# Powers copied by ScalarE, four ordered sums, and a rearranged drain and end in a fused Mamba-style mixer and FFN

### What does this kernel compute?

```python
def tok(x, log_dt, B_ri, inv_A_real, A_imag, L=512):       # h: (8, 256, 512)
    dtA = (-exp(inv_A_real) + 1j * A_imag) * exp(log_dt)[:, None]
    Ct = B[None] * C / (1 - dtA / 2) * exp(log_dt)[:, None]   # C is x
    dA = (1 + dtA / 2) / (1 - dtA / 2)
    V = dA[:, :, None] ** arange(L)
    return 2 * einsum('chn,hnl->chl', Ct, V).real
def attn(h):                                               # 64 heads of 64, chunks of 64
    gate, h_BC, dt = split(h @ W_in.T)
    hidden, Bm, Cm = split(silu(causal_conv4(h_BC) + conv_b))
    dt = softplus(dt + dt_bias); A = -exp(A_log)
    y = within_chunk_scan(hidden * dt, A * dt, Bm, Cm) + D * hidden
    y = y * silu(gate)
    return (norm_w * y * rsqrt(mean(y * y) + eps)) @ W_out.T
h = tok(x, ...)
h = layernorm(h + attn(h))
h = layernorm(h + (silu(h @ w_gate.T) * (h @ w_up.T)) @ w_down.T)
```

### What does the change do?

The powers that DVE reads out of PSUM are copied there by ACT instead of by DVE, and the squaring reads SBUF. The first sums come in four parts in the order 0, 1, 3, 2, the part that needs POOL's second piece last, and part 0 is transposed at once. Stage loads of tiles 5 and 6 wait for the last sums. Fewer products hold TensorE's clock in the first stage (14 and 3 in place of 16 and 8). Rings `one` and `M` get a third buffer, and from tile 12 on the scan runs two tiles ahead. In the drain the gated result goes to SBUF and its low part and square sums to POOL; the last output products and the mixer sum go by halves. In the FFN's end DVE takes the low parts of the last two tiles, and ScalarE's table load goes behind the last high part.

```diff
-PARTS = ((0, 48), (48, 64), (64, TT))
-TURNS = ((0, 32), (32, 48), (48, 64), (64, TT))
+PARTS = ((0, 32), (32, 48), (48, 64), (64, TT))
+ORDER = (0, 1, 3, 2)
+nth = lambda part: ORDER.index(part) + 1
 OWN = 22
 SPLIT = 12
 PIECES = ((0, 8), (8, SPLIT), (SPLIT, 16), (16, OWN))
 POOL_PIECES = ((OWN, 26), (26, TI))
-POOL_WAIT = 16
-SLOTS = tuple(range(SPLIT)) + tuple(range(OWN, TI)) + tuple(range(SPLIT, OWN))
+SLOTS = tuple(range(SPLIT)) + tuple(range(OWN, OWN + 4)) + tuple(range(SPLIT, OWN - 2)) + tuple(range(OWN + 4, TI)) + (OWN - 2, OWN - 1)
...
+MRING = 3
+AHEAD = 12
...
-        ps = [bank[:, i:i + 2, :] for i in (2, 0, 6)]
-        pt = [bank[:, 4, :], bank[:, 5, :], bank[:, 2, :], bank[:, 3, :]]
+        ps = [bank[:, 2:4, 0:256], bank[:, 2:4, 256:384], bank[:, 2:4, 384:512], bank[:, 6:8, 0:AC]]
+        pt = [bank[:, i, :] for i in (1, 4, 5, 0)]
         own = bank[:, 4:8, :].rearrange("p b n -> p (b n)")
         own_tmp = own[:, 0:2 * OWN * AC // 2].rearrange("p (k n) -> p k n", k=2)
-        own_square, *own_pow = [own[:, 2 * (OWN * AC // 2 + TI * i):2 * (OWN * AC // 2 + TI * (i + 1))].rearrange("p (k i) -> p k i", k=2)
-                                for i in range(POW)]
-        own_square = own_square[:, 0]
+        own_square = own[:, 2 * OWN * AC // 2:2 * OWN * AC // 2 + TI]
+        own_pow = [bank[:, 7, 2 * TI * i:2 * TI * (i + 1)].rearrange("p (k i) -> p k i", k=2) for i in range(7)]
+        own_pow += own_pow[0:1]
...
+        scans = lambda u: [] if u + 1 < 0 else [u + 1] if u < AHEAD else [u + 1, u + 2] if u == AHEAD else [u + 2] if u + 2 < NJ else []
+        in_sbuf = lambda u: u >= LATE - 1
+        y_read = lambda u: fy[:, u % 2] if in_sbuf(u) else y_of(u)
...
             for i in range(1, EARLY):
+                if i == STAGES - 2:
+                    sp.wait_ge(t["mm"], len(PARTS))
                 if i == STAGES:
                     sp.wait_ge(b["pd"], 1)
                 load_weights(i)
...
-            take_high(0)
+
+            for m in range(1, POW):
+                act.wait_ge(t["pw"], m + 1)
+                nc.scalar.activation(own_pow[m - 1], pw[:, m], ACT.Copy).then_inc(t["pc"], 1)
+                if m == VPOW - 1:
+                    take_high(0)
+                if m == VPOW + 2:
+                    take_high(1)
             act.wait_ge(c["par"], 16)
-            for i in (1, 2):
+            take_out_high(1)
+            for i in (2, 3):
                 take_high(i)
                 take_out_high(i)
-            take_high(3)
...
-            for part, (lo, hi) in enumerate(PARTS):
-
-                act.wait_ge(t["mm"], part + 1)
-                at, size, rows = P // GROUP * lo, (hi - lo) // 2 * AC // 4, P if part < 2 else P // 2
-                if part == 2:
-                    size = AC
+            nc.scalar.activation(one[:, 1:], one[:, 0:1].to_broadcast([P, 2, 2 * CP, CHUNK]), ACT.Copy).then_inc(g["eye"], 1)
+            for part in ORDER:
+
+                act.wait_ge(t["mm"], nth(part))
+                lo, hi = PARTS[part]
+                at, rows = P // GROUP * lo, P if part < 3 else P // 2
+                size = (hi - lo) // 2 * AC // 4 if part < 3 else AC
...
-            for part in range(len(TURNS)):
+            for part in ORDER:
                 high_part(act, part)
...
-                if 0 <= k - 1 < NJ:
-                    scan_start(k - 1)
+                for ahead in scans(u + 1):
+                    scan_start(ahead)
...
-                if k == NJ - 1:
-                    table_set(ACT.Sqrt)
                 if 0 <= u < NJ:
                     act.wait_ge(s["y"], u + 1)
                     wait(act, s["po"], u - 2)
-                    nc.scalar.activation(ys[0][:, u % 3], y_of(u), ACT.Copy).then_inc(s["yhi"], 1)
+                    nc.scalar.activation(ys[0][:, u % 3], y_read(u), ACT.Copy).then_inc(s["yhi"], 1)
                     square(u)
+                    if u == NJ - 2:
+                        table_set(ACT.Sqrt)
...
-                if m == NM - 1:
-                    table_set(ACT.Sqrt)
...
+            table_set(ACT.Sqrt)
             layer_norm_roots(act, last)
...
             for m in range(1, POW):
-                last_pow = own_pow[m - 2] if m > 1 else pw[:, 0]
                 dve.wait_ge(t["pw"], m)
-                if m > 1:
-                    dve.wait_ge(t["dv"], turned_out)
                 re, im = pw[:, m - 1, 0, :], pw[:, m - 1, 1, :]
-                put(tt(W(4), last_pow[:, 0], re, ALU.mult))
-                squares = put(tt(own_square, last_pow[:, 1], im, ALU.mult))
-                put(stt(pw[:, m, 1, :], last_pow[:, 1], 2.0, re, ALU.mult, ALU.mult))
+                put(tt(W(4), re, re, ALU.mult))
+                squares = put(tt(own_square, im, im, ALU.mult))
+                put(stt(pw[:, m, 1, :], im, 2.0, re, ALU.mult, ALU.mult))
                 if m == 1:
+                    dve.wait_ge(t["dv"], total)
+                    put(tt(fac[:, 0, :], W(9), W(0), ALU.mult))
+                    factor = put(tt(fac[:, 1, :], W(11), W(0), ALU.mult))
                     put(nc.vector.tensor_copy(V[:, :, 0:OWN, 1], pw[:, 0, :, 0:OWN]))
...
-                    dve.wait_ge(t["dv"], level)
                     if m == 2:
                         dve.wait_ge(t["v0"], 2)
                         dve.wait_ge(t["t0"], 1)
+                    dve.wait_ge(t["dv"], level)
+                    dve.wait_ge(t["pc"], m - 1)
...
                 tt(pw[:, m, 0, :], W(4), own_square, ALU.subtract).then_inc(t["pw"], 1)
-                dve.wait_ge(t["pw"], m + 1)
-                turned_out = put(nc.vector.tensor_copy(own_pow[m - 1], pw[:, m]))
                 dve.wait_ge(t["dv"], product)
...
-            dve.wait_ge(t["dv"], turned_out)
+            dve.wait_ge(t["pc"], POW - 1)
...
-            for lo, hi in PIECES[2:]:
-                apart_own(T, POW - 1, AC // 2, lo, hi)
-            dve.wait_ge(t["dv"], chain[0] - 2)
+            apart_own(T, POW - 1, AC // 2, *PIECES[2])
+            of = part_of(own_tmp, AC // 2, *PIECES[3])
+            shape = [P, 2, PIECES[3][1] - PIECES[3][0], AC // 2]
+            factor = lambda k: own_pow[POW - 2][:, k, PIECES[3][0]:PIECES[3][1]].unsqueeze(1).unsqueeze(3).to_broadcast(shape)
+            at = T[:, :, PIECES[3][0]:PIECES[3][1], :]
+            product = chain[0]
+            put(tt(of, at[:, :, :, 0:AC // 2], factor(1), ALU.mult))
+            dve.wait_ge(t["dv"], product)
             join_own(piece_done, T, AC // 2, *PIECES[2], -1)
-            dve.wait_ge(t["dv"], chain[0] - 1)
+            put(tt(at[:, :, :, AC // 2:], at[:, :, :, 0:AC // 2], factor(0), ALU.mult))
+            dve.wait_ge(t["dv"], chain[0])
             join_own(piece_done, T, AC // 2, *PIECES[3], -1)
...
+            turn(ORDER[0])
             take_out_low(1)
             take_out_low(2)
-            for part in range(len(TURNS)):
+            for part in ORDER[1:]:
                 turn(part)
             take_out_low(3)
-            for part in range(len(TURNS)):
+            for part in ORDER:
                 low_part(part)
+            nc.vector.memset(eT[:, :, :, 0:1], 0.0).then_inc(c["eT0"], 1)
...
-            for k in range(NJ + LAG + 1):
+            def add_square(u):
+
+                dve.wait_ge(s["sq"], u)
+                wait(dve, s["sqa"], u - 1)
+                if u == 1:
+                    nc.vector.tensor_copy(sqa, sq[:, 0]).then_inc(s["sqa"], 1)
+                else:
+                    tt(sqa if u < LATE - 1 else sqs[:], sqa, sq[:, (u - 1) % 2], ALU.add).then_inc(s["sqa"], 1)
+
+            for k in range(NJ + LAG):
                 u = k - LAG
-                if 0 <= u <= LATE:
+                if 0 <= u < LATE:
                     dt_hidden(u)
-                if LATE <= u < NJ - 1:
-                    scan(u + 1)
-                if u == LATE:
-                    low_y(u - 1)
-                if u == NJ:
-                    low_y(u - 1)
+                if u >= LATE - 1:
+                    for ahead in scans(u):
+                        scan(ahead)
...
-                    if u == LATE - 1:
-                        scan(u + 1)
-                    if LATE < u < NJ:
-                        low_y(u - 1)
-                    if LATE <= u < NJ - 1:
+                    if LATE - 1 <= u < NJ - 1:
                         dt_hidden(u + 1)
-                    if 1 <= u <= LATE:
-                        dve.wait_ge(s["sq"], u)
-                        wait(dve, s["sqa"], u - 1)
-                        if u == 1:
-                            nc.vector.tensor_copy(sqa, sq[:, 0]).then_inc(s["sqa"], 1)
-                        else:
-                            tt(sqa if u < LATE else sqs[:], sqa, sq[:, (u - 1) % 2], ALU.add).then_inc(s["sqa"], 1)
+                    if 1 <= u < LATE - 1:
+                        add_square(u)
                     dve.wait_ge(s["sg"], u + 1)
                     dve.wait_ge(s["y1"], 2 * u + 2)
```

(183 more changed lines are left out.)

31 lines of the change are left out of this document (13 added, 18 removed).

### Where does the old version spend its time?

How to read it: one execution, slowest core, us unless ns; L and a number is a source line. 1 busy time by engine, 2 the same in 40 slices (tenths; PEclk the granted TensorE clock), 3 DMA queues, 4 the chain that set the end, 5 groups by cost and what they waited for, 6 DMA issues and landing times.

```text
span 297.0 us, 8483 instructions; the slowest of 8 cores (296.6 to 297.0 us)
## 1 busy us (share of the span) xinstructions
PE 263.6 (89%) x2477; PEld 239.0 (80%) x2477; DVE 212.6 (72%) x573; ACT 167.7 (56%) x363; POOL 178.7 (60%) x143
## 2 busy tenths in 40 slices
PE   0057899899999999999999999997979999999990
PEld 0057699889898989989899998885779899999980
DVE  4998976888898989889898988989763232233215
ACT  2161559857666675766667576667145455445331
POOL 0789586565747566574746656443433978888810
PEclk9999999999999999999999999999999999999996
DMA  6894035999678475395695445770205755300001
GB/s 126 195 330 159 4 108 151 273 341 175 201 162 194 149 212 181 114 233 156 195 189 168 159 130 193 200 214 15 96 14 168 221 184 179 104 1 2 1 0 72
DMA packets 10253, 44.33 MB, mean 149 GB/s; under 512 B 1760, under 2 KB 2656, under 8 KB 10208
## 3 DMA queue, kind: packets, MB, share of 16 engines
q1 hardware_dynamic: 10208, 43.79, 51.2%
HBM read 43.19 MB, written 0.59 MB: 147 GB/s over the span
## 4 chain that ended last, share of the span: by engine, by line
DVE 36%; PE 34%; issue 17%; ACT 8%; DVEq 2%; ACTq 0%; POOL 0%; POOLq 0%
PE bank L208 21%; DVE cv L717 9%; PE bank L1084 9%; DVE wolo L659 5%; DVE Z L725 5%; ACT cv L449 5%; DVE bank L774 3%; DVE bank L273 2%; DVE bank L792 2%; ACT sq L432 1%; PE bank L1030 1%; ACT L253 1%; PE bank L217 1%; DVE tok_T L272 1%; DVE tok_T L278 1%
## 5 line engine op out<-in xcount | busy, mean ns | idle before, releaser
L901 POOL TENSOR_TENSOR wlo<-stage,whi 128x1024 fp32r<-128x1024 f32 x49 | 122.7, 2506 | 15.4 <-DVE acc L839 7.6
L208 PE MATMUL bank<-hhi,whi 128*128 128x268 f32 (+1 forms) x260 | 76.7, 295 | 0.0
L208 PE MATMUL bank<-hhi,wlo 128*128 128x268 f32 (+1 forms) x260 | 74.1, 285 | 0.0
L208 PE MATMUL bank<-hlo,whi 128*128 128x268 f32 (+1 forms) x260 | 73.9, 284 | 0.0
L1084 PE MATMUL bank<-wohi,ys 128*128 128x512 f32 x192 | 71.1, 412 | 0.8 <-ACT ys L478 0.6
L948 POOL TENSOR_TENSOR M<-Z,G 128x256 f32<-128x256 f32 x32 | 23.6, 737 | 64.4 <-DVE Z L725 64.4
L717 DVE SCALAR_TENSOR_TENSOR cv<-bank,par,cv 128x256 f32<-128x256 f32 x96 | 46.4, 484 | 19.2 <-ACT cv L449 12.3
L346 ACT ACTIVATE whi<-stage 128x1024 fp32r<-128x1024 f32 x49 | 51.9, 1059 | 13.2 <-DMA stage<-in_w_mix 8.0
L208 PEld LDWEIGHTS bank<-hhi,whi 128*128 128x128 f32 x260 | 48.9, 188 | 1.5 <-issue 0.2
L208 PEld LDWEIGHTS bank<-hlo,whi 128*128 128x128 f32 x260 | 49.0, 189 | 1.1
L208 PEld LDWEIGHTS bank<-hhi,wlo 128*128 128x128 f32 x260 | 48.8, 188 | 0.0
(11 more groups left out here) (181 smaller groups left out, 502.1 us busy)
## 6 DMA issues: line engine op xcount, KB each, us to landing
stage<-in_w_mix SPq DMA_DIRECT2D x32, 768.0 KB, 5.3
stage<-in_w_ffn SPq DMA_DIRECT2D x16, 768.0 KB, 5.1
DEC<-decay SPq DMA_DIRECT2D x16, 256.0 KB, 6.5
stage<-in_w_bc SPq DMA_DIRECT2D x1, 512.0 KB, 6.1
out<-acc SPq DMA_DIRECT2D x2, 256.0 KB, 2.3
tok_x<-in_x SPq DMA_DIRECT2D x1, 136.0 KB, 2.6
par<-in_par SPq DMA_DIRECT2D x1, 128.0 KB, 6.5
w_dt<-in_w_dt SPq DMA_DIRECT2D x1, 128.0 KB, 8.2
```

What stands on the lines that cost most here:

```text
L208: mm = nc.tensor.matmul(outs, wx[i % WSLOTS][:, wcol], hx(k), start=(k == 0 and nth == 0), stop=(k == KE - 1 and nth == 2))
L901: tt(wlo[i % WSLOTS][:], stage[i % STAGES][:, 0:2 * E], whi[i % WSLOTS][:].bitcast(F32), ALU.subtract).then_inc(wt["lo"], 1)
```

### What were the times without the change?

| | before |
|---|---|
| time, median of 3 runs | 298.49 us (298.48 to 298.73) |
| time of the profiled execution | 298.52 us |
| its span on the slowest core | 297.0 us (all cores 296.6 to 297.0) |
| PE busy / DVE / ACT / POOL | 263.6 / 212.6 / 167.7 / 178.7 us |
| mean granted TensorE clock of the core | 0.992 of full speed |

### Faster or slower?

New time over old: 1.0112, so slower.

The kernel after takes 302.09 us (median of 4 runs), the one before 298.61 beside it (4 runs too). In some executions a few cores run several per cent longer at a lower granted clock, here in one of the four of each kernel (316.51 and 313.32 us); all ratios leave such executions out, and the one experiment that has no other, the one with squares on a PSUM operand, is read by the spans of the six cores that were not among them. The other three take 301.62 to 302.24 us after and 298.48 to 298.73 before: a ratio of 1.0112, 95% interval 1.0092 to 1.0132, so 1.1% slower where 2% faster was forecast. The profiled execution took 301.94 us with a span of 300.4.

What follows compares the result with a forecast made beforehand. The prediction took DVE's own chain to bound the first stage. Savings of 3.3 us there, 1.8 in the drain and 0.7 at the FFN's end sum to 5.8 us, giving 292.7 us, range 290.3 to 295.6.

Steps and rivals of the forecast that it cites:

- Without the copy the join starts about 0.33 us sooner: First stage, DVE's chain: 0.33 us sooner per level, 2.6 us over eight levels, plus 0.8 from reordering the stalls.
- should then end near 31: First stage's end: transposes that ended at 34.48 us end near 31, and all that follows starts about 3.3 us sooner.
- the other bound: First stage: POOL, ending its last piece at 28.83 us and moving about 1 us less, becomes the other bound.
- The way to the other side: Clock falls in first stage, stays low into mixer; some 8 us of products take twice as long: 300.7 us; slower, 0.04.
- I count nothing for the loop: Steady mixer loop: third buffers and earlier scan do not lie on the limiting cycle, so no gain was counted.
- the cycle of VectorE and ScalarE: Mixer loop: convolution, gating, high part, weight copy, next convolution; DVE waits for ACT 20 times 0.42 us.
- The later loads of two stage tiles: Stage tiles 5 and 6 are needed only inside the mixer loop, so loading them later should cost nothing.
- The drain, 1.8 us off: Drain: `Hdt` ahead of the gating, scans done early and low parts on POOL shorten TensorE's waits, 1.8 us off.
- The norm and the FFN's end, 0.7 us off for the end: FFN's end: moving the 1.28 us table load and doing two low parts faster on DVE saves about 0.7 us.

### Why was the prediction wrong?

The forecast was 292.7 us; the kernel takes 302.09, 9.4 us more, and slower than the 298.6 of before. The main cause is one that the forecast left out: the squaring products of the power levels now read both operands from SBUF, where they had read one from PSUM, and in that form VectorE waits until the GpSimd instruction that runs beside it has ended. Squares of 0.19 us became up to 0.88 us, 4.2 us over sixteen of them. Changing only those two operands in the kernel before made it 3.9 us slower; on two cores of that run TensorE's clock stayed up and the stretch behind VectorE's chain was as long as before, and their spans were still 2.8 and 3.5 us longer. Putting a PSUM operand back in the kernel after, with the rest as changed, took 4.7 us off the median span of the cores that can be compared (299.95 to 295.2; 296.0 and 295.4 in two further executions).

The Trainium skill states this on the page "SBUF — State Buffer", section "Who interferes with whom": a VectorE instruction with two SBUF inputs contends with a GpSimd instruction that reads SBUF, and whichever came first keeps the shared ports until it is done. The trace agrees: the lengthened squares end 0.04 to 0.07 us behind the GpSimd instruction beside them, two squares that start just as one ends take 0.19 and 0.20 us from the same operands, and with a PSUM operand they keep 0.19 us beside it.

Point by point:

- **"Without the copy the join starts about 0.33 us sooner", eight levels, 2.6 us and 0.8 more.** The copy did leave VectorE's chain, and the join (the instructions that combine a level's table entries) starts 0.24 us sooner behind the power; the 0.33 was read to the copy's end at 16.15 us, but the join had begun at 16.06. This is the step that failed: it counted what left VectorE and not what the new operands do to what stays. VectorE's last join moved from 31.35 to 33.47 us instead of to about 28. Even with a PSUM operand it ends at 30.09 us, 1.3 sooner than before and not 3.4: from the first squares to the last, that chain takes 12.79 us where it took 13.11. At the short levels the squares now wait for ScalarE's copy, which ends at 17.36 us in one of them, ahead of a square at 17.46.
- **The transposes "should then end near 31".** They ended at 38.90 us. The forecast assumed that work behind the last join would not grow. From that join to the next products it took 5.57 us instead of 2.95. One reason is order: GpSimd was taken for the other bound, so its sums were put last, but its part was ready at 29.75 us and VectorE's at 33.47; they stand on TensorE behind transposes that wait for VectorE, and start at 35.67. With that part moved ahead the stretch was 4.17 us and the kernel took 300.21 us, although a part of that gain may be a clock that came back sooner. The other reason is the clock. On a core with the clock up and the PSUM operand, in the changed order, the stretch was 4.51 us: 1.56 above before with no part of it the clock's.
- **The way to the other side: TensorE's clock, held by fewer products, falls to its lower level.** It did, from 29 to 42.6 us, and the direction of the result came with it, but as the smaller part; that the 300.7 us of this way lies near the measured time is luck. The forecast took the fall for 8 us; two cores of one execution of the version with the PSUM operand, one at half clock from 31.7 to about 38.5 us and one at 1.00 in that stretch, differ by 1.4 us in span, 0.5 of that from an earlier chain. Products that only hold the clock were then raised from 14 and 3 to 22 and 6: one core of eight kept 1.00 through the stage, and its span was 298.7 us, against 300.1 for that core in the kernel after and 297.0 before; the slowest core lost the clock all the same, and the kernel gained nothing. Nor are fewer such products needed for the fall: with the 16 and 8 of before it fell on six of eight cores once the squares read SBUF. With squares on a PSUM operand, the sums reordered and 14 and 3 of them it fell on all eight. Ahead of the fall on the slowest core of the kernel after TensorE had been idle for 3.06 and then 1.08 us between holding products and groups of small sums. With 22 and 6 the first of these gaps was 0.95 us on the core that kept the clock and 1.17 on the slowest, which lost it. Which placing of holding products keeps the clock here was not tried and stays open.
- **"I count nothing for the loop".** The loop gave 0.70 us over the stretch from the first scan product to the drain: TensorE's scan products come every 5.12 us from 69 to 198 us, but for one step of 5.52, where before they came every 5.12 only to about 105 us and every 5.16 from there. So the cycle of VectorE and ScalarE that the forecast took for a fixed limit no longer sets the pace: until about 133 us the chain that ended last now runs over TensorE's products, while VectorE's waits for ScalarE are still there, 6.7 us in 17 after 8.4 in 20. No run isolates which of the changes gave it. The later loads of two stage tiles, counted as free, show no cost: no wait for a DMA stands in the trace after from 38 to 90 us.
- **The drain, 1.8 us off.** It took 0.47 us more. TensorE's largest wait for `Hdt` shrank, from 1.18 to 0.54 us, as foreseen, but the low parts and square sums now queue on GpSimd, at 0.72 us or more each, and TensorE waits 0.93 us for the last square sums ahead of the last tile's products. This is read from the two traces alone.
- **The norm and the FFN's end, 0.7 us off for the end.** The norm gave 0.56 us, not counted, and the end 0.49 us. The low parts on VectorE and the table load behind went as forecast; the size was a little off.

So the rest of the program gave 1.6 us (0.36, 0.70, 0.56 and 0.49 less 0.47), and the first stage took 5.0: 2.1 in VectorE's chain, 2.6 in the stretch behind it, 0.3 in the products that follow at the lower clock. By the core that kept its clock, about 1 us of the 2.6 is the clock's and 1.5 the new order's. With squares on a PSUM operand and the sums in the other order the same kernel takes 296.90 us, 0.65% below before; so the miss is in those two places for 5.2 of its 9.4 us, and the rest is in the terms that were sized too high (the chain even without the wait, the stretch behind it with the clock down, and the drain).

### What carries over to other kernels?

When an operand is moved between PSUM and SBUF on VectorE, look at what GpSimd runs in the same stretch before counting the instruction at its old length: a short product with two SBUF inputs can take as long as the GpSimd instruction beside it, and a copy into PSUM that looks like waste may be there to avoid that. On an engine that works in program order, put what is ready first: sums that wait for nothing belong ahead of transposes that do.

### What was not expected of the hardware?

- VectorE's 34-column products took 0.19 us with one PSUM operand and up to 0.88 with two in SBUF, beside a GpSimd instruction of 0.84 us that kept its own time in both forms.
- The same program kept the full clock on core 5 and lost it on core 4 in one execution, with chains that differ by less than half a microsecond (29.63 and 30.09 us). Adding products to hold it, 11 in all, held it through the first stage on one core of eight; on the slowest it fell twice.
